# Two attention layers on eight cores: context projection and second attention reordered, half of the row norms moved to GpSimd

**Profiler page.** How to read it: one execution, slowest core, us unless ns; L and a number is a source line. 1 busy time by engine, 2 the same in 40 slices (tenths; PEclk the granted TensorE clock), 3 DMA queues, 4 the chain that set the end, 5 groups by cost and what they waited for, 6 DMA issues and landing times.

```text
span 666.2 us, 9348 instructions; the slowest of 8 cores (652.8 to 666.2 us)
## 1 busy us (share of the span) xinstructions
PE 561.2 (84%) x3511; PEld 405.4 (61%) x3511; DVE 359.5 (54%) x509; ACT 232.2 (35%) x439; POOL 177.3 (27%) x155
## 2 busy tenths in 40 slices
PE   1899686999999999999899878988778898999643
PEld 1866464777776666655555478887536565666522
DVE  4683755556654666177687854544744454542502
ACT  3522131223121111368766554450113243343240
POOL 1532004003140200020010134442416464785210
PEclk9999798999999999999998898988768999999955
DMA  8377224443449972497582119694498280300001
GB/s 254 118 212 177 105 84 135 127 152 101 159 136 229 264 202 63 95 220 176 151 244 68 62 63 228 204 209 128 154 235 172 56 198 8 120 2 1 9 1 37
DMA packets 49360, 89.21 MB, mean 134 GB/s; under 512 B 4815, under 2 KB 25423, under 8 KB 45149
## 3 DMA queue, kind: packets, MB, share of 16 engines
q1 hardware_dynamic: 49309, 88.55, 49.3%
HBM read 60.58 MB, written 27.93 MB: 133 GB/s over the span
## 4 chain that ended last, share of the span: by engine, by line
PE 44%; DVE 9%; DMA 8%; POOL 6%; issue 5%; ACT 4%; SPq 2%; POOLq 1%; ACTq 0%; DVEq 0%
PE ctx_acc L748 14%; PE att_outs L1200 8%; PE att_pair L1245 7%; DMA ffn_raw<-w2T 4%; PE att_pair L1117 3%; DVE kept_x L1093 3%; POOL att_sums L1061 3%; POOL ffn_w_lo L1397 2%; DMA k_lo<-ctx_out_lo 2%; DMA att_q_stack<-q_hi 2%; ACT att_probs L1043 2%; PE ctx_tops L699 2%; PE recur_z L1968 2%; PE out_acc L1302 2%; PE ffn_y L1512 1%
## 5 line engine op out<-in xcount | busy, mean ns | idle before, releaser
L1043 ACT ACTIVATE att_probs<-att_pair 128x540 f32<-128x540 f32 x192 | 108.5, 626 | 89.7 <-PE att_pair L1245 89.7
L1245 PE MATMUL att_pair<-att_q_stack,att_k_stack 97*128 97x270 f32 (+2 forms) x512 | 96.9, 314 | 11.5 <-ACT att_probs L1043 10.2
L1245 PEld LDWEIGHTS att_pair<-att_q_stack,att_k_stack 97*128 97x128 f32 (+2 forms) x512 | 74.0, 197 | 40.1 <-ACT att_probs L1043 33.1
L1200 PE MATMUL att_outs<-att_probs,att_v 128*32 128x270 f32 (+1 forms) x768 | 75.3, 418 | 0.0
L1061 POOL TENSOR_TENSOR att_sums<-att_sums,att_probs 128x540 f32<-128x540 f32 x46 | 65.3, 1419 | 26.3 <-ACT att_probs L1043 22.4
L1061 DVE TENSOR_TENSOR att_sums<-att_sums,att_probs 128x1080 f32<-128x1080 f32 x46 | 58.4, 1271 | 20.1 <-ACT att_probs L1043 18.2
L1093 DVE TENSOR_TENSOR kept_x<-kept_x,att_pair 128x540 f32<-128x540 f32 x60 | 43.0, 717 | 37.2 <-PE att_pair L1117 35.3
L748 PE MATMUL ctx_acc<-ctx_x_hi,ctx_w_hi 128*128 128x512 f32 x128 | 55.1, 430 | 1.3 <-DVE ctx_out_lo L558 0.7
L748 PE MATMUL ctx_acc<-ctx_w_hi,ctx_x_hi 128*128 128x512 f32 x128 | 55.6, 435 | 0.4 <-DVE ctx_out_lo L560 0.4
L963 POOL MEMSET att_k_stack<- 1x2048 f32 (+1 forms) x14 | 25.2, 1803 | 105.7 <-DMA k_lo<-ctx_out_lo 62.6
L748 PE MATMUL ctx_acc<-ctx_x_hi,ctx_w_lo 128*128 128x512 f32 x128 | 51.2, 400 | 0.0
(11 more groups left out here) (245 smaller groups left out, 969.0 us busy)
## 6 DMA issues: line engine op xcount, KB each, us to landing
k_lo<-ctx_out_lo SPq DMA_DIRECT2D x32, 256.0 KB, 2.7
v<-ctx_out_rows SPq DMA_DIRECT2D x32, 256.0 KB, 2.7
att_k_stack<-k_hi SPq DMA_DIRECT2D x32, 256.0 KB, 6.7
att_v<-v SPq DMA_DIRECT2D x8, 1024.0 KB, 12.3
att_k_stack<-k_hi SPq DMA_DIRECT2D x16, 512.0 KB, 11.7
ctx_x_in<-ctx SPq DMA_DIRECT2D x4, 1024.0 KB, 8.4
k_hi<-ctx_out_hi SPq DMA_DIRECT2D x16, 256.0 KB, 2.5
att_k_stack<-k_lo SPq DMA_DIRECT2D x16, 256.0 KB, 6.4
```

What stands on the lines that cost most here:

```text
L1043: act.activation(out, ring[X % len(ring)].rearrange("p (n t) -> p n t", n=2)[:, :, 0:TQ], ACT.Exp, scale=layer.scale).then_inc(self.probs_ ...
L1200: ins = pe.matmul(self.outs[h * HD:(h + 1) * HD, 0:TQ], self.v_sb[:, n % 2, kt, h * HD:(h + 1) * HD], new[:, h * TQ:(h + 1) * TQ], start=( ...
L1245: ins = pe.matmul(ring[X % len(ring)][:, h % 2 * TB:h % 2 * TB + TQ], k_st[s][0:rows, u * P:(u + 1) * P], q_st[s][0:rows, h, :], start=(s ...
```

**Timings so far.**

| | before |
|---|---|
| time, median of 3 | 668.93 us |
| profiled execution | 668.05 us |
| its span on the slowest core (core 7) | 666.2 us |
| TensorE busy | 561.2 us (84%) |
| VectorE busy | 359.5 us (54%) |
| ScalarE busy | 232.2 us (35%) |
| GpSimd busy | 177.3 us (27%) |
| Context stage, from the chain of waits | about 0 to 280 us |
| attention of layer 1 | about 468 to 611 us |

**Task.**

```python
# layer 0: x (2, 1024, 512), ctx (2, 2048, 512), 16 heads of 32
q = layernorm(q_x, ln_q_g, ln_q_b) @ Wq.T
kv = layernorm(kv_x, ln_kv_g, ln_kv_b) @ Wkv.T          # k and v of 2048 context tokens
attn = softmax(einsum('bhqd,bhkd->bhqk', q, k) * scale)
x = q_x + einsum('bhqk,bhkd->bhqd', attn, v) @ Wo.T + bo
x = x + silu(x @ W1.T + b1) @ W2.T + b2
# layer 1: 8 heads of 64, the same context
x = x + mha(layernorm(x, g1, beta1), layernorm(ctx, g1, beta1), W_qkv, b_qkv, W_o, b_o)
U = (layernorm(x, g2, beta2) @ W_in.T + b_in) @ Bmat
s_t = silu(s_{t-1} @ A.T) + U_t                         # scan over the tokens
out = x + states @ Cmat + (program_probs.mean(axis=1) @ W_prog.T + b_prog)
```

**Change tried.** In Context, the load of block b+1 is issued ahead of the store of the group beside it; the statistics of a block stand behind the folds of their group, one group later for blocks 3 and 4; the norms of blocks 3 and 4 stand with V0 m = 0, and of blocks 2 to 4 VectorE normalizes two of four tiles and GpSimd the other two. The coarse scores have new places, none with K0 m = 3 or V0 m = 0 of blocks 1 to 3. The first group waits for its features one by one. ScalarE runs one small operation ahead of its first wait for data, and GpSimd waits for that one. In the attention of layer 0 the split of the output weights, the rounding of outputs and one sum on TensorE come some units later. In the attention of layer 1 the loads have another order (queries of head pair 1 and then the fourth head's keys, ahead of the load for the product beside and the second values), the first steps of the next pair stand between the last ones of the first, each with one of two fold buffers, the product beside moves into units 1 and 2 of the first pair, and a step goes between scores and values where a burst of values follows. A parameter `burst` is added and is 2 in both layers, which is what was there.

```diff
-        self.stats_at = {at((self.K0, b, 2 if b == 1 else 1)): b + 1 for b in range(1, KB)}
-        self.norm_at = {at((self.V0, b, 0) if b == 1 else (self.K0, b, 3)): b + 1 for b in range(1, KB)}
+        self.stats_at = {at((self.K0, b, 2)): b + 1 for b in range(1, KB)}
+        self.norm_at = {at((self.V0, b, 0)): b + 1 for b in range(1, KB)}
...
-        self.load_at = {2: 2, at((self.V0, 1, 3)): 3, at((self.V0, 2, 3)): 4}
+        self.load_at = {3: 2, at((self.V0, 1, 3)): 3, at((self.V0, 2, 3)): 4}
...
-        self.TOPS_AT, self.TWO_AT = at((self.V0, 1, 0)), at((self.V1, 1, 0))
-        each = [self.TOPS_AT + k for k in range(len(tiles))]
-        each += [each[-1] + 1 + i // 2 for i in range(4)]
-        while len(each) < len(self.steps):
-            j = each[-1]
-            each.append(j if j >= self.TWO_AT and each.count(j) < 2 else j + 1)
-        self.tops_at = {j: [k for k, i in enumerate(each) if i == j] for j in sorted(set(each))}
+        places = []
+        for j in range(at((self.V0, 1, 1)), len(self.groups) - 1):
+            n, b, m = self.groups[j]
+            if n in (self.K0, self.V0):
+                places += [j] * (b == KB or m != (3 if n == self.K0 else 0))
+            else:
+                places += [j] * (1 + j % 2)
+        kinds = [kind for kind, _, _ in self.steps]
+        self.tops_at, place = {}, iter(places)
+        for k, kind in enumerate(kinds):
+            if kind != "row":
+                j = next(place)
+            self.tops_at.setdefault(j, []).append(k)
...
+            if j in self.load_at:
+                load_x(self.load_at[j])
             store(j)
             if j in loads:
                 load_weight(loads[j])
-            if j in self.load_at:
-                load_x(self.load_at[j])
...
+        pool.wait_ge(self.asked, 1)
...
+            if b > 1:
+                pool.wait_ge(self.rstd_done, b + 1)
+                for t in range(tiles // 2, tiles):
+                    pool.tensor_scalar(self.x_in[:, t, :], self.x_in[:, t, :], self.mv[:, t, 0:1], self.rstd[:, t:t + 1],
+                                       ALU.subtract, ALU.mult).then_inc(self.norm_done, 1)
...
-            for t in range(tiles):
+            for t in range(tiles if b < 2 else tiles // 2):
...
-                for kc in features:
-                    dve.wait_ge(self.scaled_done, kc + 1)
-                    dve.tensor_copy(self.xt[0][0][:, kc, :], self.scaled[:, kc, :]).then_inc(self.hi_done, 1)
-                for kc in features:
-                    dve.wait_ge(self.hi_done, kc + 1)
-                    dve.tensor_tensor(self.xt[0][1][:, kc, :], self.scaled[:, kc, :],
-                                      self.xt[0][0][:, kc, :].bitcast(F32), ALU.subtract).then_inc(self.lo_done, 1)
+                for kc in range(KC + 1):
+                    if kc < KC:
+                        dve.wait_ge(self.scaled_done, kc + 1)
+                        dve.tensor_copy(self.xt[0][0][:, kc, :], self.scaled[:, kc, :]).then_inc(self.hi_done, 1)
+                    if kc:
+                        dve.wait_ge(self.hi_done, kc)
+                        dve.tensor_tensor(self.xt[0][1][:, kc - 1, :], self.scaled[:, kc - 1, :],
+                                          self.xt[0][0][:, kc - 1, :].bitcast(F32), ALU.subtract).then_inc(self.lo_done, 1)
...
-            if j in self.stats_at:
-                statistics(self.stats_at[j])
...
                 fold(k)
+            if j in self.stats_at:
+                statistics(self.stats_at[j])
...
+        act.wait_ge(self.cleared, 1)
+        act.activation(self.var_eps[:, :], K.halfpow[:, :], ACT.Copy).then_inc(self.asked, 1)
...
-            if m == 0:
-
-                pe.wait_ge(self.lo_done, KC * (b + 1))
...
-                    for k in tops[kc // 2:kc // 2 + 1]:
+                    for k in tops[0:1] if kc == 1 else tops[1:]:
                         top_step(k)
                 if kc == KC // 2 and b_turned > 1:
                     turn(b_turned, turned[1:])
+                if m == 0:
+                    pe.wait_ge(self.lo_done, KC * b + kc + 1)
...
-               pe_units=((9, 13), (9, 13, 14, 15)), lag=2, ahead=0,
+               pe_units=((9, 13), (11, 13, 14, 15)), lag=2, ahead=0, burst=2,
...
+        order = list(range(self.USES - self.NP - 1))
+        ends, coming = list(range(self.USES - self.NP - 1, self.USES)), list(range(self.USES, self.BEFORE))
+        for i, end in enumerate(ends):
+            order += coming[i:i + 1] + [end]
+        self.order = order + coming[len(ends):]
+        self.place = {at: i for i, at in enumerate(self.order)}
...
-        self.HIGH_UNIT, self.LOW_UNIT = self.NORM_UNIT + 2, self.NORM_UNIT + 3
+        self.HIGH_UNIT, self.LOW_UNIT = self.NORM_UNIT + 4, self.NORM_UNIT + 5
+        self.LATE_UNIT = self.LOW_UNIT - 3
...
+                self.folds = [self.fold, self.fold if spent is None else spent[:, WIDTH:2 * WIDTH]]
...
+    def step_at(self, i):
+        at = self.order[i] if i < self.BEFORE else i
+        return *divmod(at, self.USES), self.pairs[i % self.PAIRS if i < self.BEFORE else -1]
...
+    def load_second_values(self, sp):
+        self.load_values(sp, 1)
     def load_second(self, sp):
-
-        self.load_keys(sp, range(self.EARLY, self.EARLY + 1))
-        self.load_values(sp, 1)
 
         sp.wait_ge(self.q_stored, 32)
         self.load_queries(sp, 1)
+        self.load_keys(sp, range(self.EARLY, self.EARLY + 1))
...
-        if self.beside is not None:
-            self.beside.keep(act)
...
+                if U == layer.lag + 1 and self.beside is not None:
+                    self.beside.keep(act)
...
-        wait(pe, self.small_free, at - self.PAIRS + 1 if at < self.BEFORE and kind == "max" else at)
+        free = i - self.PAIRS + 1 if i < self.BEFORE else i
+        if kind != "max":
+            free = max(free, self.place_of(self.USES * g + x - 1) + 1)
+        wait(pe, self.small_free, free)
...
-            if n == KC - 1:
-                for stage in self.late:
-                    stage.split(dve)
             for u in range(KT):
+                if n == KC - 1 and u == self.LATE_UNIT:
+                    for stage in self.late:
+                        stage.split(dve)
...
-            for at in range(self.BEFORE):
-                self.product(pe, at, before)
-                if at == self.USES - 1 and self.beside is not None:
-
-                    for piece in range(KC + 1):
-                        self.beside.multiply(pe, piece)
+            for i in range(self.BEFORE):
+                self.product(pe, i, before)
...
+                values = self.values_in(U)
                 for pair in range(NP):
-                    for at in steps[pair:pair + 1]:
-                        self.product(pe, at, before)
+                    if not (values and NP == 1):
+                        for i in steps[pair:pair + 1]:
+                            self.product(pe, i, before)
...
+                    if values and NP == 1:
+                        for i in steps[0:1]:
+                            self.product(pe, i, before)
+                    if pair == 0 and values:
+                        for V in values:
                             multiply_v(*divmod(V, KT))
-                for at in steps[NP:]:
-                    self.product(pe, at, before)
+                for i in steps[NP:]:
+                    self.product(pe, i, before)
+                if n == 0 and 0 < u <= layer.lag and self.beside is not None:
+                    for piece in range(KC // 2 * (u - 1), KC // 2 * u + (u == layer.lag)):
+                        self.beside.multiply(pe, piece)
...
-            ([product.load, attention1.load_second], [attention1, out1], []),
+            ([attention1.load_second, product.load, attention1.load_second_values], [attention1, out1], []),
```

More of the change, by code:

```diff
@@ L264, in __init__ @@
             self.steps += [("max", g, kt) for kt in range(KT)] + [("turn", g, 0), ("row", g, 0)]
-        self.TOPS_AT, self.TWO_AT = at((self.V0, 1, 0)), at((self.V1, 1, 0))
-        each = [self.TOPS_AT + k for k in range(len(tiles))]
-        each += [each[-1] + 1 + i // 2 for i in range(4)]
-        while len(each) < len(self.steps):
-            j = each[-1]
-            each.append(j if j >= self.TWO_AT and each.count(j) < 2 else j + 1)
-        self.tops_at = {j: [k for k, i in enumerate(each) if i == j] for j in sorted(set(each))}
+        places = []
[11 more added lines that the diff above has]
+            self.tops_at.setdefault(j, []).append(k)
         self.rows_laid = [k + 1 for k, step in enumerate(self.steps) if step[0] == "row"]
-        assert each[-1] < len(self.groups)
         self.KEYS_AT = at((self.K1, 3, 0))
@@ L312, in __init__ @@
             self.cols_loaded, self.cleared, self.made = c.sem("cols_loaded"), c.sem("cleared"), c.sem("made")
-            self.own_loaded = c.sem("own_loaded")
+            self.own_loaded, self.asked = c.sem("own_loaded"), c.sem("asked")
```

(63 more changed lines are left out.)

**Effect.** Change in run time: -1.3%.

| | before | changed |
|---|---|---|
| time, median of 20 runs | 669.33 us | 660.86 us |
| ratio to before, 95% interval | | 0.9874 (0.9855 to 0.9893) |
| span on the slowest core of the profiled execution | 666.2 us (core 7) | 657.3 us (core 2) |

What follows compares the result with a forecast made beforehand. The prediction took TensorE to bound Context, except where it is held. Its terms, 11 + 2.5 + 1.5 - 1.5 + 3 + 1.5 = 18 us, led from 668.9 to 651 us, with a range of 641 to 662 us.

Steps and rivals of the forecast that it cites:

- The two waits for a fold: Context: TensorE stood 12.0 us in two waits for folds; earlier load and later statistics take about 11 us away.
- GpSimd's tiles leave up to 1 us at each of three turns: Context: GpSimd's norms cost two tiles at about 1.04 us, next to two on VectorE; charged 1.5 us.
- The clock gives 2.5 us back: Between 60 and 100 us the clock was granted 0.91, a loss of 3.6 us; 2.5 counted as regained.
- The changes in layer 0's attention count as nothing: Layer 0's attention: its changes were counted as no gain and no loss.
- The first group waits for its features one by one: First group: waiting feature by feature should save about 1.5 of its 4.3 us.
- The start of layer 1's attention: Layer 1's attention: steps between closing ones fill short waits, product moves into the loop, second queries load earlier; 3 us.
- Steps between scores and values: Layer 1's attention: 1.5 us counted for the steps between scores and values.
- The way to the slow side: Context turns wait equally through GpSimd's norms and later statistics, keys arrive some 6 us late: about 675 us; slower, chance 0.06.

**Why the prediction was right in direction and more than twice too large.**

The forecast was 651 us, 18 us faster; measured were 660.9 us, 8.5 us faster. The main cause of the gap is one term. Handing two of four norms of a block to GpSimd was charged 1.5 us and cost 15.6 us: with all four put back on VectorE the kernel took 645.3 us (interval 640.7 to 649.9), and nothing else was changed in it. What made the kernel faster at all is a term that was sized at 1.5 us and is worth 10.5: placing the coarse-score step of the next head pair between the scores and the values in layer 1's attention. By stages, Context was to gain 13.5 us and lost 5.8, layer 0 was to stay and lost 1.1, and layer 1's attention was to gain 4.5 us and gained 14.7. So the forecast had the direction right largely by luck: the term that carries the gain was one of its smallest, and without it the kernel took 671.4 us, no faster than before.

- **The two waits for a fold, 12.0 us, would go: right.** They fell to 0.2 us. With all norms on VectorE, Context ends 6.7 us sooner than before, not the 15 us counted for these waits, the clock and the first group together. Between 30 and 140 us TensorE is then idle 7.8 us less and loses 3.9 us less to the clock, but behind 140 us it is idle 3.8 us more, 2.9 of that in two new waits for the maximum of the coarse scores.
- **GpSimd's tiles leave up to 1 us at each of three turns, charged 1.5 us: the step that failed.** The duration was taken from another operation on GpSimd of the same shape (1040 ns). The norm, one tile with two per-partition scalars, took 2207 ns there against 546 ns on VectorE, and still 2067 ns while VectorE was idle. The pair took 4.4 us on the path where VectorE needs 1.9 us for all four, and TensorE stood 9.5 us at three turns, with all four on VectorE 1.5 us. The Trainium skill, page "GPSIMD Engine Reference", section 4.1 (Engine selection), says that elementwise operations with one input run there at roughly line rate; here one with one tensor input took four times as long as on VectorE, and the measurement decides.
- **The clock gives 2.5 us back: wrong in sign.** Each 3 us wait was followed by 3.4 to 6.0 us with the clock at 0.50, so the clock cost more than before: granted between 40 and 75, 75 and 110, and 110 and 135 us were 0.90, 0.95 and 0.86 on the slowest core, against 0.94, 0.97 and 0.93. With the norms on VectorE all three were 1.00, so this miss follows from the one before it.
- **The changes in layer 0's attention count as nothing: wrong, in two parts that nearly cancel.** The later split of the output weights held back the load of the feed-forward weights by 14 us, and VectorE stood 4.6 us for it ahead of the last reciprocals; the projection stage grew from 9.1 to 16.1 us. With the split alone put back, the kernel took 654.1 us and the projection stage 9.1. The attention itself became 5.9 us shorter (102.7 to 96.8), and keeps most of that with the split put back (97.2 us). Before, ScalarE stood 5.7 us there for GpSimd's normalized output between 340 and 400 us, and in the changed kernel, where the rounding comes later, it did not; that this is the cause was not tried alone.
- **The first group waits for its features one by one, 1.5 us: the wait went, the gain did not come.** Its wait fell from 4.3 to 1.2 us and it began 2.8 us sooner, but the turn behind it then waited 3.6 us instead of 1.3 for the first block's norm and the lower clock followed, and the first group on the context began at 29.4 us in both kernels.
- **The start of layer 1's attention, 3 us: right as a net figure, as far as it can be told.** With this start put back (plain order of the steps, old order of the loads, the product beside at their end) the kernel took 663.6 us against 660.9, and the interval does not exclude no difference; it comes from a start 9.0 us longer and a loop 4.4 us shorter. The forecast said that the fourth head's keys, now loaded behind the queries, would take back most of the gain; TensorE waited 3.7 to 4.9 us for them.
- **Steps between scores and values, 1.5 us: the right direction, the size wrong by seven times.** The forecast gave no mechanism for it. With the steps put back ahead of the scores the kernel took 671.4 us, because two steps with only one unit's scores between them leave too little time for the fold of 0.72 us on VectorE. TensorE's waits for these folds were 7.0 us there and 1.6 us as changed; two units took 3.34 us there and 2.83 us as changed.
- **The way to the slow side, both waits back at the turns and the keys some 6 us late, for 675 us: its waits came, its total did not.** The waits at the turns were 9.5 us and not 12.0, and the wait for the keys, 4.7 us on the slowest core, stood inside a start that became 6.7 us shorter.

**What to carry to other kernels.**

Work is divided between two engines by each one's own duration of that very operation, not in halves and not by a neighbouring row: a half on an engine four times as slow makes the whole later than if it had stayed. When a piece of work is put off because its result is needed late, look for what else waits on it; here the memory that it frees was the target of the next stage's load, and the late split of layer 0's output weights cost 6.8 us. In a chain that alternates between two engines, place the long foreign work evenly between its links: moving one 0.4 us step per two units was worth 10.5 us here.

**What was not expected of the hardware.**

- A norm of a 128x512 float tile (subtract and multiply by two per-partition scalars) took 2207 ns on GpSimd and 546 ns on VectorE, while a product of such a tile with one broadcast column took GpSimd 1040 ns. With VectorE idle the norm still took GpSimd 2067 ns, beside VectorE's norms 2350 ns.
- Waits of TensorE of about 3 us (the longest 3.6) were followed by 3.4 to 6.0 us at clock 0.50, and those of 5.4 and 6.6 us by 3.2 and 4.7 us of it. In these traces the clock's price went by the number of such waits, about 5 us of lower clock for each by the medians over the cores, not by their length. Short stops went both ways: with the norms on VectorE, a wait of about 1 us at a turn was followed by none, but a wait of 1.5 us at 176 us, for the maximum of the coarse scores, was followed by 3.4 us at 0.50 on six of eight cores.
